# Every third dense chunk of the last stretch of a GNN layer pair, centred on the vector engine instead of on TensorE

## The chip, the cores and the metric

The kernel runs on one core of a Trainium2 chip. The metric is the time of one launch on the device, in microseconds (us). Engines are named as in the profile: PE is TensorE's matrix multiply (PEld its weight load), DVE the vector engine, ACT the scalar engine, POOL GpSimd, SP the sync engine, which issues most of the DMAs. SPq is its queue.

## The reference

There are 100,000 nodes with 64 float32 features and 25,000 edges, sorted by destination (`dst = 100000 * u**2`, so low nodes have more edges).

```
h = max(layernorm(x), 0)
x = x + gcn2(h)              # two graph convolutions with self term:
                             # agg = (segment_sum((h*inv_out)[src]*mask, dst) + h*inv_out) * inv_in
                             # h = leaky_relu(agg @ W + b, 0.01), twice
h = max(layernorm(x), 0)
x = x + edge_conv(h)         # ssp MLP on edge_attr_128 (25000 x 128) gives w, m = h[src] * w * edge_attr_64,
                             # segment mean over dst, then two ssp layers 64 x 64
return x
```

`layernorm` takes the mean from each row of 64 and divides by the root of the variance plus 1e-5. The degrees are over the edges with `src != dst`. `ssp` is softplus less log 2.

## The kernel before

The work falls into two kinds. The *edge work* handles only the rows that some edge touches: 196 tiles of 128 edges in 25 groups of eight ("octets"), in stages B, A, C and D, with gathers and scatters by indirect DMA on POOL. The *dense work* computes the first layer pair for all 100,000 rows as if no edge reached them, and stores the result to the output; POOL then overwrites the touched rows by indirect DMAs (L2473), octet by octet.

The dense work is cut in 98 chunks of 1024 rows, held as 128 partitions x 8 rows x 64 features (128x512). It is laid out in ticks `m`, three for each chunk, and each engine has its own order of steps within a tick. These orders are what matters here. For chunk `c` of tick group `c` (`m // 3 == c`):

- PE, first tick: transposes of the input of `c` into bank e0 (L1239), the first weight product of chunk `c-2` (L1288, bias L1291), the bias closing of `c-4` (L1303). Second tick: the centring product of `c`, four matmuls by a 128x128 matrix into bank d1 (L1277); transposes of `hs` of `c-1` (L1239). Third tick: second weight product of `c-3` (L1262, bias L1264).
- ACT, first tick: Ln and Exp of the variance of `c-1` (L1639, L1640), Relu of `c-4` (L1654), copy of the transposed input of `c` into `xT` (L1616), Relu of `c-2` (L1649). Second tick: Square of centred `c` (L1634), copy of the transposed `hs` of `c-1` (L1616).
- DVE, first tick: four small steps of a Newton iteration and `hs` of `c-1` (L2055 to L2063), `h2` of `c-4` (L2084), `h1T` of `c-2` (L2079). Second tick: variance of `c` (L2050). Third tick: output `ot` of `c-4` (L2090).

Bank d1 holds the centred chunk until `hs` has read it, so the centring product of `c` waits for `hs` of `c-1` (`need(pe, S["hs"], c)`). e0 is one bank too: every transpose waits until ACT has copied the transpose before.

For some chunks, the set `by_rows`, the mean is taken off on DVE instead: `dense_centre` in DVE's first tick, behind `h1T`, sums each row (L2072), scales the sum (L2073) and adds it to the input (L2074). PE's transposes and centring product and ACT's copy of the input are then left out for that chunk, and Square and `hs` read the centred rows. Before the change `by_rows` is `range(11, 64)`: 53 chunks, those that run beside the stages C and D. The centred rows go to `xT`, the same buffer that ACT's copy uses.

Chunks 64 to 97 run after the edge work, in the point `("E", 0, 0)` (the last pass; it starts with the second tick of chunk 63). SP stores chunk `c-5` in tick group `c` and then confirms, two chunks later, that a store has landed. POOL's scatter of an octet waits for `s_stored` to reach a count worked out from the octet's destinations:

```python
pool.wait_ge(S["res"], o + 1)
pool.wait_ge(s_stored, pool.value_load(chunks_due[:, o:o + 1], min_val=1, max_val=NBLK))
```

Of the kernel before, what the change touches and what calls it, by code (L numbers as in the profile page):

```python
# [5 lines left out]
ACT = mybir.ActivationFunctionType  # L6
# [7 lines left out]
P = 128  # L14
# [10 lines left out]
def need(eng, signal, count):  # L25

    if count > 0:
        eng.wait_ge(signal, count)


def gnn_kernel(nc, x, src, dst, radial, edge_h, gW1, gb1, gW2, gb2,
               sW1, sb1, sW2, sb2, sW3, sb3, sW4, sb4, out):
    N, D = x.shape
# [7 lines left out]
    W = J * D  # L41
    NBLK = -(-N // BLOCK)
# [18 lines left out]
    def nt(o):  # L61

        return min(J, T - o * J)
# [34 lines left out]
    with ExitStack() as ctx:  # L98
        def sb(name, shape, dt=F32):
            return ctx.enter_context(nc.sbuf_tensor(name, shape, dt))  # L100
# [37 lines left out]
        with ExitStack() as ph:  # L138
# [3 lines left out]
            def sem(name):  # L142
                signals.append(nc.alloc_semaphore(name))
                return signals[-1]

            bank0 = ph.enter_context(nc.psum_tensor("bank0_count", [P, 512], F32))
            given = sb("given", [EP, 2, EC], I32)
# [146 lines left out]
        with ExitStack() as ph:  # L294
# [25 lines left out]
            S = {n: sem("s1_" + n) for n in ("to", "oxc", "co", "orl", "wo", "oln", "or0", "or1", "or2", "ors", "yd")}  # L320
# [59 lines left out]
            def gathered(o, ring):  # L380

                return 16 * sum(nt2(n) for n in range(o % ring, o + 1, ring))
# [656 lines left out]
        VS, VG, VX, VOUT = 3, 5, 8, 3  # L1039
# [6 lines left out]
        thirds = {"B": 31, "AC": 6, "C": 72, "CD": 6, "D": 75}  # L1046
        parts, given = {}, 0
        for stage, count in thirds.items():
            at = [p for p in points if p[0] == stage]
            for i, point in enumerate(at):  # L1050
                upto_part = given + (i + 1) * count // len(at) - i * count // len(at)
                parts[point] = range(given, upto_part)
                given = upto_part
        parts.update({("C", k, i): range(0) for k in range(NO - 2, C_LAST) for i in range(4)})
        parts[("E", 0, 0)] = range(given, 3 * TICKS)
        assert thirds["B"] % 3 == 1
        by_rows = range(-(-thirds["B"] // 3), -(-given // 3))
        batch_of = [next(j for j, e in enumerate(BATCH_ENDS) if o < e) for o in range(NO)]
        batch_start = (0,) + BATCH_ENDS[:-1]
        hist_beat = [min(o + 6, 22 + (o - 16) // 2) for o in range(NO)]  # L1060
# [2 lines left out]
        with ExitStack() as ph:  # L1063
# [3 lines left out]
            def sem(name):  # L1067
                return ph.enter_context(nc.semaphore(name))

            e0, e1, e2, e3, fl, d1, d2, d3 = [ph.enter_context(nc.psum_tensor(f"bank2_{n}", [P, 512], F32))  # L1070
                                              for n in ("e0", "e1", "e2", "e3", "fl", "d1", "d2", "d3")]
# [5 lines left out]
            def carve(*shape):  # L1077
# [60 lines left out]
            s1T = sb("s1T", [P, W])  # L1138
            xin = sb("xin", [P, VX, W])
            xT = sb("xT", [P, W])  # L1140
            sq = sb("sq", [P, W])
            var = sb("var", [P, J])
            mean = sb("mean", [P, J])
            lr = sb("lr", [P, 6, J])
            hs = sb("hs", [P, W])
# [31 lines left out]
            S = {n: sem("s2_" + n) for n in (  # L1177
# [8 lines left out]
            def wide(col, n):  # L1186

                return col.unsqueeze(2).broadcast_to([P, n, D])
# [21 lines left out]
            def landed(o, ring, each=1):  # L1210

                return 16 * each * (o // ring + 1)
# [17 lines left out]
            with nc.Block() as block:  # L1230
                @block.tensor
                def _(pe):
# [13 lines left out]
                    def turn_edges(what, o, rows, n):  # L1246

                        need(pe, S["uc"], edge_turns[0])
                        for q in range(n // 2):
                            last = pe.transpose(d1[:, q * P:(q + 1) * P], rows[:, q * P:(q + 1) * P], ident[:])  # L1250
                        edge_turns[0] += 1
                        turned[(what, o)] = edge_turns[0]
                        last.then_inc(S["u"], 1)

                    def copied(what, o):

                        pe.wait_ge(S["tc"], turned[(what, o)])
# [13 lines left out]
                    def dense_cen(c):  # L1271
                        copied("x", c)
                        need(pe, S["hs"], c)
                        if c == by_rows.stop:
                            pe.wait_ge(S["uc"], edge_turns[0])
                        for q in range(4):
                            last = pe.matmul(d1[:, q * P:(q + 1) * P], xT[:, q * P:(q + 1) * P], center2[:],  # L1277
                                             start=True, stop=True)
                        last.then_inc(S["cen"], 1)
# [243 lines left out]
                    def step_tx(o):  # L1523
                        g = 2 * NO + o
                        pe.wait_ge(s_xs[g % VG], gathered(g))
                        if o == 0:
                            pe.wait_ge(S["hs"], by_rows.start)
                        turn_edges("xd", o, xs[:, g % VG], nt(o))

                    def step_dc(o):  # L1530
# [40 lines left out]
                    def step_w4(o):  # L1571
# [3 lines left out]
                        weigh(e3, s1T, sW4_2, 4, nt2(o)).then_inc(S["w4"], 1)  # L1575

                    step_tx(0)
                    for k in range(D_LAST):
                        if k < NO:
# [22 lines left out]
                def _(act):  # L1602
# [8 lines left out]
                    def copy(what, o, to, n):  # L1611

                        copies[0] += 1
                        assert turned[(what, o)] == copies[0]
                        act.wait_ge(S["t"], copies[0])
                        act.activation(to[:, 0:n], e0[:, 0:n], ACT.Copy).then_inc(S["tc"], 1)  # L1616
# [7 lines left out]

                    def dense_xc(c):
                        need(act, S["cen"], c)
                        if c == by_rows.stop:
                            act.wait_ge(S["hs"], c)
                        copy("x", c, xT, W)

                    def dense_sq(c):
                        act.wait_ge(S["cen"], c + 1)
                        need(act, S["var"], c)
                        act.activation(sq[:], xT[:] if c in by_rows else d1[:], ACT.Square, scale=0.125).then_inc(S["sq"], 1)  # L1634

                    def dense_r0(c):
                        act.wait_ge(S["var"], c + 1)
# [394 lines left out]
                def _(dve):  # L2032
                    steps = [0]

                    def link(ins):

                        steps[0] += 1
                        ins.then_inc(s_dve, 1)
                        dve.wait_ge(s_dve, steps[0])
# [13 lines left out]
                    def dense_hs(c):  # L2053
                        dve.wait_ge(S["r0"], c + 1)
                        dve.scalar_tensor_tensor(lr[:, 2], var[:], EPS, lr[:, 1], ALU.add, ALU.mult).then_inc(S["r1"], 1)  # L2055
                        dve.wait_ge(S["r1"], c + 1)
                        link(dve.scalar_tensor_tensor(lr[:, 3], lr[:, 2], -0.5, lr[:, 1], ALU.mult, ALU.mult))
                        dve.scalar_tensor_tensor(lr[:, 4], lr[:, 3], 1.5, lr[:, 1], ALU.add, ALU.mult).then_inc(S["rs"], 1)
                        dve.wait_ge(S["rs"], c + 1)
                        link(dve.tensor_tensor(lr[:, 5], lr[:, 4], out_scale2[:, c * J:(c + 1) * J], ALU.mult))  # L2060
                        if c > 0:
                            dve.wait_ge(S["t"], turned[("hs", c - 1)])
                        dve.scalar_tensor_tensor(hs[:].rearrange("p (j d) -> p j d", d=D),  # L2063
                                                 (xT if c in by_rows else d1)[:].rearrange("p (j d) -> p j d", d=D), 0.0,
                                                 wide(lr[:, 5], J), ALU.max, ALU.mult).then_inc(S["hs"], 1)

                    def dense_centre(c):

                        dve.wait_ge(s_xin[c % VX], landed(c, VX))
                        dve.wait_ge(S["hs"], c)  # L2070
                        rows_in, rows_to = [v.rearrange("p (j d) -> p j d", d=D) for v in (xin[:, c % VX], xT[:])]
                        link(dve.tensor_reduce(mean[:], rows_in, AX_X, ALU.add))  # L2072
                        link(dve.tensor_scalar(mean[:], mean[:], -1.0 / D, None, ALU.mult))  # L2073
                        dve.tensor_tensor(rows_to, rows_in, wide(mean[:], J), ALU.add).then_inc(S["cen"], 1)  # L2074
# [429 lines left out]
```

## Time and profile before

| | us |
|---|---|
| median of 3 runs | 1841.42 |
| lowest, highest | 1834.07, 1841.65 |
| profiled execution, its time | 1835.7 |
| its span | 1834.1 |
| PE busy | 1414.2 (77%) |
| DVE busy | 1241.9 (68%) |
| ACT busy | 838.9 (46%) |
| POOL busy | 1292.3 (70%) |
| mean granted TensorE clock | 0.889 |

The span goes from the first to the last instruction of the profiled execution. Busy times are averages over stages with different limits: what matters for a change in the last 200 us is read from the rows of these 200 us. A matmul's end in the profile is modelled. Matmuls on float32 data are recorded as two instructions of each, so that the four centring matmuls of a chunk stand as x8.

### The profile page before, as it was taken

How to read it: one execution, taken by the hardware profiler on the slowest of the kernel's cores; microseconds unless marked ns; L12 is line 12 of the kernel's file. 1: busy time of each engine (PE TensorE's matmuls, PEld its weight loads, DVE VectorE, ACT ScalarE, POOL GpSimd, SP SyncE). 2: the span in 40 equal slices, each digit the busy share in tenths (PEclk: the TensorE clock that was granted, in tenths of full speed). 3: DMA queues.
4: the chain of work that ended last, by engine and by line, in shares of the span. 5: the costliest groups of instructions: out<-in, count | busy, mean ns of one | idle time of the engine just before them, and what ended most of it. 6: DMA issues, size and time to landing. Idle time of an engine off the chain costs nothing.

```text
span 1834.1 us, 28285 instructions
## 1 busy us (share of the span) xinstructions
PE 1414.2 (77%) x9006; PEld 1119.6 (61%) x9006; DVE 1241.9 (68%) x2997; ACT 838.9 (46%) x1931; POOL 1292.3 (70%) x1211
## 2 busy tenths in 40 slices
PE   3799886567666578888877777877788887779993
PEld 1466555456555456767766666756777776657772
DVE  6999872247657856666667656975676666678883
ACT  0233334456465434444433223434565556566662
POOL 6888776578878877777357777727777567777732
PEclk9899986788798789999979889988898889889997
DMA  1222234667576347787756565855355354334431
GB/s 47 56 63 63 61 70 108 190 190 233 146 211 180 99 107 169 176 184 164 173 150 186 160 172 165 236 156 151 94 146 134 93 146 110 86 96 132 133 117 47
DMA packets 446076, 247.55 MB, mean 135 GB/s; under 512 B 363261, under 2 KB 391228, under 8 KB 445780
## 3 DMA queue, kind: packets, MB, share of 16 engines
q1 hardware_dynamic: 408168, 214.47, 42.8%
q0 software_dynamic: 37760, 31.26, 7.2%
q8 instruction: 74, 1.21, 0.3%
q14 instruction: 74, 0.61, 0.1%
HBM read 155.46 MB, written 91.69 MB: 135 GB/s over the span
## 4 chain that ended last, share of the span: by engine, by line
PE 37%; POOL 20%; issue 10%; ACT 7%; DVE 7%; DMA 1%; POOLq 0%; ACTq 0%; DVEq 0%; SPq 0%
POOL p_cio L2402 13%; POOL p_xs L2411 6%; PE bank_e L1399 5%; PE bank_fl L1388 4%; PE bank_e L1262 4%; PE bank_e L1239 3%; PE bank_d L1262 3%; PE bank_d L1277 2%; PE bank_d L1288 2%; PE bank_e L1492 2%; PE bank_e L1536 2%; PE bank_d L1250 2%; PE bank_e L1453 1%; PE bank_e L1424 1%; PE bank_e L1437 1%
## 5 line engine op out<-in xcount | busy, mean ns | idle before, releaser
L2402 POOL DMA_INDIRECT p_cio<-table_c,row_u x196 | 235.3, 1201 | 82.0 <-issue 59.4
L2411 POOL DMA_INDIRECT p_xs<-table_x,p_code_x x196 | 205.4, 1048 | 111.1 <-issue 57.3
L2473 POOL DMA_INDIRECT out_dram<-p_res,out_u x198 | 203.7, 1029 | 110.7 <-issue 61.8
L522 POOL DMA_INDIRECT p_own<-in_x_dram,p_dst_u x198 | 234.9, 1187 | 64.4 <-issue 60.0
L2411 POOL DMA_INDIRECT p_xs<-table_h,p_code_c x196 | 204.2, 1042 | 99.0 <-issue 59.4
L2411 POOL DMA_INDIRECT p_xs<-in_x_dram,src_u x196 | 203.7, 1039 | 59.7 <-issue 59.7
L620 PE MATMUL bank<-p_hot_hi,p_hot_lo 128*128 128x392 f16 x784 | 153.4, 346 | 20.9 <-DVE p_hot_hi L965 20.4
L620 PEld LDWEIGHTS bank<-p_hot_hi,p_hot_lo 128*128 128x128 f16 x784 | 76.9, 101 | 90.0 <-DVE p_hot_hi L965 34.9
L1262 PE MATMUL bank_d<-gW,p_h1T 128*128 128x128 f32 x784 | 113.4, 292 | 2.7 <-DVE p_h L2084 2.6
L1262 PEld LDWEIGHTS bank_d<-gW,p_h1T 128*128 128x128 f32 x784 | 107.2, 208 | 4.8 <-issue 4.1
L1288 PE MATMUL bank_d<-p_hsT,gW 128*128 128x512 f32 x196 | 103.6, 610 | 4.0 <-ACT p_hsT L1616 4.0
L1399 PE MATMUL bank_e<-p_y,p_seg 128*128 128x64 f32 (+1 forms) x784 | 102.7, 289 | 0.0
L1399 PEld LDWEIGHTS bank_e<-p_y,p_seg 128*128 128x128 f32 x784 | 102.2, 210 | 0.2
L2050 DVE TENSOR_REDUCE p_var<-p_sq 128x8 f32<-128x512 f32 x98 | 67.0, 683 | 45.1 <-ACT p_sq L1634 44.2
L2084 DVE SCALAR_TENSOR_TENSOR p_h<-bank_d,p_rel 128x512 f32<-128x512 f32 x98 | 67.3, 687 | 37.4 <-PE bank_d L1303 34.9
L1616 ACT ACTIVATE p_res<-bank_e 128x512 f32<-128x512 f32 (+2 forms) x75 | 44.2, 590 | 99.4 <-PE bank_e L1239 90.4
L1649 ACT ACTIVATE p_rel<-bank_d 128x512 f32<-128x512 f32 x98 | 58.2, 594 | 53.7 <-PE bank_d L1291 52.2
L1388 PE MATMUL bank_fl<-p_seg,p_y 128*128 128x100 f32 x392 | 77.4, 352 | 0.0
L1239 PE MATMUL bank_e<-ident,p_hs 128*128 128x128 f32 x392 | 66.9, 298 | 11.9 <-DVE p_hs L2063 9.2
L1303 PE MATMUL bank_d<-bias,ones 65*128 65x512 bf16 x98 | 40.0, 408 | 46.5 <-ACT p_rel L1654 46.5
L1634 ACT ACTIVATE p_sq<-p_xT 128x512 f32<-128x512 f32 x53 | 33.2, 627 | 81.7 <-DVE p_xT L2074 81.6
L1364 PE MATMUL bank_e<-p_res 128*128 128x198 f16 x196 | 25.6, 283 | 56.3 <-DVE p_res L2176 56.3
(383 smaller groups left out, 3836.0 us busy)
## 6 DMA issues: line engine op xcount, KB each, us to landing
p_seg<-seg_d SPq DMA_DIRECT2D x72, 512.0 KB, 5.3
p_xin<-in_x_dram SPq DMA_DIRECT2D x97, 256.0 KB, 3.0
out_dram<-p_ot SPq DMA_DIRECT2D x97, 256.0 KB, 2.1
p_res<-in_edge_attr_dram SPq DMA_DIRECT2D x24, 512.0 KB
p_res<-dst_rows SPq DMA_DIRECT2D x24, 512.0 KB, 6.4
seg_d<-p_seg SPq DMA_DIRECT2D x24, 512.0 KB, 6.4
table_h<-p_res SPq DMA_DIRECT2D x48, 256.0 KB, 5.8
table_x<-p_res SPq DMA_DIRECT2D x48, 256.0 KB, 2.6
```

Source lines behind the costliest of these rows:

```text
L522: pool.indirect_dma_start(own[:, o % VO, t * D:(t + 1) * D], None, x, bass.IndirectOffsetOnAxis(ap=dst_u[:, n:n + 1], axis=0), bounds_chec ...
L620: last = pe.matmul(bank[b][:, 0:HC], hot_lo[:, n % GROUP, b // 2, (b % 2) * P:(b % 2 + 1) * P], hot_hi[:, n % GROUP, b // 2, :], start=Fal ...
L1239: last = pe.transpose(e0[:, q * P:(q + 1) * P], rows[:, q * P:(q + 1) * P], ident[:])
L1262: pe.matmul(to[:, q * P:(q + 1) * P], rows[:, q * P:(q + 1) * P], w[:], start=(q == 0), stop=False, skip_group_check=True)
L1288: pe.matmul(d2[:], gW1_2[:], hsT[:], start=True, stop=False, skip_group_check=True)
L1388: last = pe.matmul(fl[:, at:at + 4 * (REPEAT // 2)].rearrange("p (r t k) -> p r t k", t=2, k=2), rows(q), seg[:, g % VS, 2 * q:2 * q + 2, ...
L1399: last = pe.matmul(e3[:, t * D:to], seg[:, g % VS, t, :], y[:, o % 2, t // 2, at:at + to - t * D], start=(t == 0), stop=False, skip_group_ ...
L2050: dve.tensor_reduce(var[:], sq[:].rearrange("p (t d) -> p t d", d=D), AX_X, ALU.add).then_inc(S["var"], 1)
L2084: dve.scalar_tensor_tensor(h2[:], d3[:], SLOPE, rel2[:], ALU.mult, ALU.add).then_inc(S["h2"], 1)
L2402: pool.indirect_dma_start(cio[:, n, :], None, table_c, bass.IndirectOffsetOnAxis(ap=row_u[:, n:n + 1], axis=0), bounds_check=last_c, oob_i ...
L2411: pool.indirect_dma_start(xs[:, g % VG, t * D:(t + 1) * D], None, table, bass.IndirectOffsetOnAxis(ap=rows[:, n:n + 1], axis=0), bounds_ch ...
L2473: pool.indirect_dma_start(out, bass.IndirectOffsetOnAxis(ap=out_u[:, n:n + 1], axis=0), res[:, n, :], None, bounds_check=last_node, oob_is ...
```

## The change

The set `by_rows` gets 11 chunks more: 66, 69, ... 96, every third of the last pass. Centred rows go to a buffer of their own, `xC`, and no longer to `xT`. With that, ACT's wait at chunk 64 (its copy into `xT` had to wait until `hs` of chunk 63 had read it) is taken out.

```diff
-        by_rows = range(-(-thirds["B"] // 3), -(-given // 3))
+        late_start = -(-given // 3)
+        by_rows = set(range(-(-thirds["B"] // 3), late_start)) | set(range(late_start + 2, NBLK, 3))
...
+            xC = sb("xC", [P, W])
...
-                        if c == by_rows.stop:
+                        if c == late_start:
                             pe.wait_ge(S["uc"], edge_turns[0])
...
-                            pe.wait_ge(S["hs"], by_rows.start)
+                            pe.wait_ge(S["hs"], min(by_rows))
...
                         need(act, S["cen"], c)
-                        if c == by_rows.stop:
-                            act.wait_ge(S["hs"], c)
                         copy("x", c, xT, W)
...
-                        act.activation(sq[:], xT[:] if c in by_rows else d1[:], ACT.Square, scale=0.125).then_inc(S["sq"], 1)
+                        act.activation(sq[:], xC[:] if c in by_rows else d1[:], ACT.Square, scale=0.125).then_inc(S["sq"], 1)
...
-                                                 (xT if c in by_rows else d1)[:].rearrange("p (j d) -> p j d", d=D), 0.0,
+                                                 (xC if c in by_rows else d1)[:].rearrange("p (j d) -> p j d", d=D), 0.0,
...
-                        rows_in, rows_to = [v.rearrange("p (j d) -> p j d", d=D) for v in (xin[:, c % VX], xT[:])]
+                        rows_in, rows_to = [v.rearrange("p (j d) -> p j d", d=D) for v in (xin[:, c % VX], xC[:])]
```

`late_start` is 64. The two conditions with it and with `min(by_rows)`, which is 11, mean what they meant before.

## Rows read from the trace of the kernel before

**Rows 1.** Busy time of each engine in 25 us of the last pass (windows).

```profile
core 0: us, PE busy (x) PEld busy (x) DVE busy (x) ACT busy (x) POOL busy (x), PEclk, DMA share, GB/s
1675.00:1700.00 25.00, 24.46 (x168) 17.36 (x166) 20.85 (x50) 16.89 (x38) 19.21 (x20) 1.00 0.41 135
```

**Rows 2.** Timeline's end: start, duration (us), engine, line, operation [idle before <-releaser].

```profile
1798.85 0.69 DVE L2063 SCALAR_TENSOR_TENSOR p_hs<-bank_d,p_lr 128x512 f32<-128x512 f32 x1
...
1807.20 0.69 DVE L2090 TENSOR_TENSOR p_ot<-p_h,p_xin 128x512 f32<-128x512 f32 x1
...
1809.12 0.98 POOL L2473 DMA_INDIRECT out_dram<-p_res,out_u  x1 [22.73 <-SPq L1852]
...
1825.85 0.98 POOL L2473 DMA_INDIRECT out_dram<-p_res,out_u  x1 [0.30 <-issue]
```

**Rows 3.** Timeline of one chunk of the last pass, `hs` to `hs`.

```profile
1723.11 0.69 DVE L2063 SCALAR_TENSOR_TENSOR p_hs<-bank_d,p_lr 128x512 f32<-128x512 f32 x1
...
1723.45 0.39 PE L1303 MATMUL bank_d<-bias,ones 65*128 65x512 bf16 x1
...
1723.88 0.69 DVE L2084 SCALAR_TENSOR_TENSOR p_h<-bank_d,p_rel 128x512 f32<-128x512 f32 x1
...
1723.95 1.13 PE L1277 MATMUL bank_d<-center,p_xT 128*128 128x128 f32 x8
...
1725.12 0.60 ACT L1634 ACTIVATE p_sq<-bank_d 128x512 f32<-128x512 f32 x1 [0.96 <-PE bank_d L1277]
...
1725.75 0.69 DVE L2050 TENSOR_REDUCE p_var<-p_sq 128x8 f32<-128x512 f32 x1 [0.58 <-ACT p_sq L1634]
...
1726.35 0.68 DVE L2090 TENSOR_TENSOR p_ot<-p_h,p_xin 128x512 f32<-128x512 f32 x1
...
1727.85 0.69 DVE L2063 SCALAR_TENSOR_TENSOR p_hs<-bank_d,p_lr 128x512 f32<-128x512 f32 x1
```

**Rows 4.** Timeline of chunk 63, centred by rows, and of 64 behind it.

```profile
1630.95 0.69 DVE L2063 SCALAR_TENSOR_TENSOR p_hs<-p_xT,p_lr 128x512 f32<-128x512 f32 x1
1631.56 0.68 DVE L2084 SCALAR_TENSOR_TENSOR p_h<-bank_d,p_rel 128x512 f32<-128x512 f32 x1
...
1632.76 0.67 DVE L2072 TENSOR_REDUCE p_mean<-p_xin 128x8 f32<-128x512 f32 x1
...
1633.46 0.32 DVE L2073 TENSOR_SCALAR p_mean<-p_mean 128x8 f32<-128x8 f32 x1
1633.81 0.69 DVE L2074 TENSOR_TENSOR p_xT<-p_xin,p_mean 128x512 f32<-128x512 f32 x1
1634.54 0.63 ACT L1634 ACTIVATE p_sq<-p_xT 128x512 f32<-128x512 f32 x1 [3.45 <-DVE p_xT L2074]
...
1635.80 0.63 PE L1239 MATMUL bank_e<-ident,p_xin 128*128 128x128 f32 x4 [2.06 <-ACT p_hsT L1616]
...
1637.30 0.69 DVE L2063 SCALAR_TENSOR_TENSOR p_hs<-p_xT,p_lr 128x512 f32<-128x512 f32 x1
...
1637.55 0.39 PE L1303 MATMUL bank_d<-bias,ones 65*128 65x512 bf16 x1
...
1638.72 1.16 PE L1277 MATMUL bank_d<-center,p_xT 128*128 128x128 f32 x8 [0.79 <-ACT p_xT L1616]
...
1642.65 0.69 DVE L2063 SCALAR_TENSOR_TENSOR p_hs<-bank_d,p_lr 128x512 f32<-128x512 f32 x1
```

**Rows 5.** Durations of the scaling step L2073, all 53 of it (min/median/max in ns).

```profile
L2073 DVE TENSOR_SCALAR p_mean<-p_mean x53: 170/172/426, 938.3 to 1633.5; 128x8 f32<-128x8 f32 x53
```

**Rows 6.** Windows of 4 us late in the kernel, columns as in rows 1.

```profile
1532.00:1536.00 4.00, 2.22 (x19) 1.75 (x16) 3.73 (x7) 3.90 (x8) 3.18 (x3) 1.00 0.13 29
...
1576.00:1580.00 4.00, 2.13 (x14) 1.16 (x12) 1.57 (x3) 3.84 (x7) 3.09 (x4) 0.99 0.78 212
1580.00:1584.00 4.00, 3.08 (x13) 2.53 (x14) 3.80 (x11) 1.56 (x4) 3.09 (x4) 0.50 0.07 24
...
1632.00:1636.00 4.00, 1.91 (x15) 1.34 (x14) 3.24 (x7) 1.20 (x3) 3.08 (x4) 1.00 0.23 79
```

## The prediction

> **What bounds the kernel now.** I read the end first, because the change touches only chunks 64 to 97. The timeline of the last 40 us shows POOL issuing its last 14 scatters back to back from 1809.12 to 1826.83, after an idle time of 22.73 us that SP's confirmation ended [rows 2]. In SP's order that confirmation stands behind the store of chunk 96, and the output of chunk 96 was finished at 1807.20 + 0.69 = 1807.89, 1.2 us ahead of POOL's start. So the dense work sets the end: POOL has over 20 us to spare up to there, and what comes after (14 scatters, then 7.3 us to the end of the span) follows at a fixed distance. A microsecond lost or won in chunks 64 to 96 is one at the end.
>
> Next the windows of the last pass: in 25 us PE is busy 24.46 and DVE 20.85, with the clock at full, 2.4 GHz [rows 1]. By that view PE is the bound at 98%, and giving PE's work to DVE looks good. The timeline of a single chunk says otherwise. From `hs` to `hs` it is 4.74 us [rows 3], and over the 33 chunks from `hs` of 64 at 1642.65 to `hs` of 97 at 1798.85 it is 156.20 / 33 = 4.73 us each [rows 2, 4]. Within it everything hangs on one string: `hs` ends at 1723.80, the centring product starts at 1723.95 (it needs bank d1, which `hs` has just left), Square at 1725.12, the variance at 1725.75, the output step behind it on DVE at 1726.35, the small steps, `hs` again at 1727.85 [rows 3]. Each starts within about 0.15 us of the one before. PE is the second bound, and just under the first: its bias closing L1303 ends at 1723.84, 0.11 before the centring product starts [rows 3]. So two limits nearly coincide: a ring through PE, ACT and DVE of 4.73 us, and PE's own work of 24.46 / 25 x 4.73 = 4.63 us. Relief for PE alone can give at most 0.1 us a chunk while the ring stays.
>
> **The change part by part.**
>
> *Centring by rows, 11 chunks.* It takes the product out of the ring and puts the three steps of `dense_centre` in, but on DVE behind `h2` of `c-4` and `h1T` of `c-2`, which were beside the ring until now. They ran while PE centred. The trace has exactly this case once in the last pass, chunk 63: `hs` of 62 starts at 1630.95, `h2` at 1631.56, the row sum at 1632.76, the scaling at 1633.46, the subtraction at 1633.81, Square at 1634.54, `hs` at 1637.30, which makes 6.35 us [rows 4]. The scaling took 0.32 there against a median of 0.172 [rows 5], so the same ring with the median is 6.20. From sum start to subtraction start it is 1.05 us in chunk 63; over all 53 chunks it is either 0.91 or some 1.06, and in stage D, beside the same scatters on POOL, mostly the longer. I take 6.30. The ring grows by 6.30 - 4.73 = 1.57 us; the bounds are 1.47 and 1.62. `h2` could start later than in chunk 63, since behind two full chunks PE ends L1303 late (0.77 us after the start of `hs` [rows 3], against 0.61 in chunk 63 [rows 4]). But the chunk in question has no input transposes ahead of L1288 on PE (they take 0.63 [rows 4], less their overlap with the next product), and 0.16 of that is enough, so I keep 0.61. 11 x 1.57 = 17.3 us (16.2 to 17.8).
>
> *What PE and ACT lose in work* (transposes, product, copy of these chunks) is worth nothing on the ring: in chunk 63 PE stands idle for 2.06 us before its next transposes [rows 4], waiting for ACT's copy of `hs`, which is queued behind the late Square. Those transposes and what follows them on PE end at 1637.55 + 0.39 = 1637.94, just as `hs` ends at 1637.99 [rows 4]. So the next chunk's product is not held up at full clock, but has no slack either, and that chunk takes the old 4.73.
>
> *The wait taken out at chunk 64.* `hs` of 63 to `hs` of 64 is 5.35 us [rows 4], 0.62 more than the others. ACT's copy into `xT` waited for `hs` and the product for the copy; the transposes were ready since 1636.43. With `xC` the copy runs under `hs`, and the product goes as in any chunk. Gain 0.62 us, once. For chunks 11 to 63 the new buffer changes no wait: DVE writes and reads it in its own order, and nothing else used `xT` there. The changed conditions (64, 11) wait for the same counts as before. SP's loads run three chunks ahead and its queue gets nothing new; its stores wait for later outputs, and POOL behind them has its 22.73 us of idle time before the last gate [rows 2].
>
> *The clock.* In the last pass it stays at full because PE never rests. Each new chunk by rows gives PE an idle stretch of 2.06 us as in chunk 63. Before the last pass, such stretches are often followed by a fall to 1.2 GHz: 1576 to 1580 has PE busy 2.13 of 4 us, and the next 4 us run at 0.50; after 1532 to 1536 (2.22) and 1632 to 1636, which is chunk 63 itself (1.91), it holds [rows 6]. Of the 16 windows of 4 us between 1400 and 1640 with PE busy under 2.35, 11 contain a fall or have one in the next window. The falls last some 3.5 us, a few 7 or 10. Half the clock for 3.5 us costs PE 1.75 us of work, and PE has no slack in the two full chunks behind. Part of a fall can lie in the idle stretch itself, so I take 1.6 us for each. As to their number, I take half of the 11 chunks, 5.5: fewer than 11 in 16, since chunk 63 had none and the work around is denser. 5.5 x 1.6 = 8.8 us; the ends are 0 and 11 x 1.75 = 19.3.
>
> The Trainium skill ("TensorE: Matmul & The Clock Gate", section "HAM oscillation — how this bites in real kernels") sets the harm at idle gaps of PE longer than any that the change makes. By that rule the clock term would be zero; the falls after gaps of 1.8 to 2.6 us in this trace speak against it, and the trace decides.
>
> *The sum:* 17.3 - 0.6 + 8.8 = +25.5 us. Against the profiled execution (1835.7, span 1834.1) that is 1861.2. The median shown is 5.7 above that execution, and runs lie at either end of 1834 to 1842, so I name a value between: 1862 us.
>
> **The rivals.**
>
> 1. *The ring lengthens, but the clock holds.* For it: chunk 63, with the same idle stretch, at full clock throughout [rows 6]. Against it: 11 falls after 16 such windows. It gives +16.7 us: 1852 to 1858.
>
> 2. *PE really is the bound, and the ring gives way: faster.* For it: PE at 98%, DVE at 83% [rows 1]. If only busy time counted, three chunks would need on DVE 3 x 20.85 / 25 x 4.73 = 11.8 us and 1.6 for the centring, 13.4 in all, against 14.2 now; PE, relieved of some 1.5, would need less. That is 11 x 0.8 + 0.6 = 9.4 us less: about 1826 against the profiled execution, 1832 against the median. It needs DVE to do the centring in its idle time, 0.58 us before each variance and some 0.2 elsewhere, instead of between `h1T` and Square. It decides from the point where a chunk by rows takes less than 4.73 from `hs` to `hs`. Against it: chunk 63 took 6.35 with all its inputs there, and DVE's order leaves no other place.
>
> 3. *The lengthened ring is given back in part.* The full chunk behind one by rows could be shorter than 4.73 with PE rested. The ring's own members forbid more than the 0.1 between L1303 and the product: 22 x 0.1 = 2.2 us, so at least +14 at full clock. To reach "no change", some 15 us would have to come from elsewhere; the only candidate is that the end is POOL's after all, and its 22.73 us of idle time would have to be no wait on the dense work. Price then: 0.
>
> **How the numbers follow.** Forecast, longer ring and some falls of the clock (three to eight): 0.50, 1853 to 1869. Ring with two falls or fewer: 0.30, 1850 to 1858. Falls in nearly every chunk, or longer ones: 0.09, 1868 to 1880. Faster by rival 2: 0.06. Little or no change: 0.05. Range: 1849 to 1874. It takes in the bounds of the ring (16.2 to 17.8), falls from none to about ten, and the spread of the runs. I leave out the faster and unchanged cases and the worst of the clock. 0.5% (9 us) is about what a measurement of this kernel can tell from no change. All forms of the longer ring lie beyond it: slower 0.89, within 0.05, faster 0.06.
>
> **What the changed profile would show.** The steps L2072 to L2074 stand 64 times instead of 53, the last 11 between 1650 and the end. `hs` to `hs` is 6.2 to 6.35 us for chunks 66, 69, ... and 4.73 for the others, except where the clock fell; 63 to 64 is 4.73. PE's share of busy time in the last pass falls from 98% to under 85%, with an idle stretch of 2 us before the input transposes of 67, 70, ... In windows of the last pass the granted clock falls to 0.50 for some 3.5 us at about half of these places, and the chunks there take 1.5 us longer. POOL's idle time before its last gate grows by the whole loss. The prediction is wrong if the chunks by rows show less than 5.5 us (the ring is not what I read), if the clock never falls or falls each time (then 1852 or 1872), or if POOL's last scatter does not move with `hs` of 97.

## The result, and the profile after

The changed kernel takes 1860.39 us (median of 4 runs, 1857.91 to 1861.89), the kernel before 1838.8 (4 runs, 1834.07 to 1841.65). The ratio is 1.0122, with a 95% interval of 1.0101 to 1.0143: some 22 us slower. The forecast was 1862, with a range of 1849 to 1874. The profiled execution of the changed kernel took 1861.13 us, its span is 1859.3.

Line numbers of PE and of ACT's copies are two higher than before (L1239 is L1241, L1277 is L1279, L1303 is L1305, L1616 is L1618); DVE's are the same.

The windows of the last pass, as in [rows 1]: over the same 25 us, and over 200 us.

```profile
core 0: us, PE busy (x) PEld busy (x) DVE busy (x) ACT busy (x) POOL busy (x), PEclk, DMA share, GB/s
...
1675.00:1700.00 25.00, 20.42 (x125) 13.92 (x125) 19.87 (x45) 12.81 (x29) 19.18 (x20) 0.93 0.37 118
...
1625.00:1825.00 200.00, 168.13 (x998) 113.17 (x996) 158.79 (x362) 109.50 (x242) 101.69 (x99) 0.91 0.32 105
```

PE is relieved, as meant: 20.42 of 25 us. DVE is no busier (19.87 against 20.85), although it has more to do for each chunk: there are fewer chunks in the 25 us. And the clock, full before, is 0.93.

The timeline's end, as in [rows 2]:

```profile
1829.39 0.68 DVE L2090 TENSOR_TENSOR p_ot<-p_h,p_xin 128x512 f32<-128x512 f32 x1
1832.43 0.69 DVE L2090 TENSOR_TENSOR p_ot<-p_h,p_xin 128x512 f32<-128x512 f32 x1
1834.35 0.98 POOL L2473 DMA_INDIRECT out_dram<-p_res,out_u  x1 [27.24 <-SPq L1852]
...
1851.11 0.98 POOL L2473 DMA_INDIRECT out_dram<-p_res,out_u  x1 [0.30 <-issue]
```

`hs` of 97 starts at 1823.86 there, against 1798.85: +25.0. POOL's first of the last 14 scatters is at 1834.35, against 1809.12: +25.2. The span grew by 25.2. So everything passed through to the end unhidden; POOL only waits longer in all (27.24 instead of 22.73 before this gate, the rest before earlier ones: in the page, its idle time ahead of these scatters is 137.9 us against 110.7 before).

The first chunk by rows and the one behind it, as in [rows 3, 4]:

```profile
1645.22 0.69 DVE L2063 SCALAR_TENSOR_TENSOR p_hs<-bank_d,p_lr 128x512 f32<-128x512 f32 x1
...
1645.83 0.68 DVE L2084 SCALAR_TENSOR_TENSOR p_h<-bank_d,p_rel 128x512 f32<-128x512 f32 x1
...
1647.02 0.68 DVE L2072 TENSOR_REDUCE p_mean<-p_xin 128x8 f32<-128x512 f32 x1
...
1647.73 0.17 DVE L2073 TENSOR_SCALAR p_mean<-p_mean 128x8 f32<-128x8 f32 x1
1647.94 0.69 DVE L2074 TENSOR_TENSOR p_xC<-p_xin,p_mean 128x512 f32<-128x512 f32 x1
1648.66 0.63 ACT L1634 ACTIVATE p_sq<-p_xC 128x512 f32<-128x512 f32 x1 [2.84 <-DVE p_xC L2074]
...
1649.92 0.94 PE L1241 MATMUL bank_e<-ident,p_xin 128*128 128x128 f32 x4 [1.92 <-ACT p_hsT L1618]
...
1650.65 1.91 PE L1290 MATMUL bank_d<-p_hsT,gW 128*128 128x512 f32 x2
...
1651.43 0.69 DVE L2063 SCALAR_TENSOR_TENSOR p_hs<-p_xC,p_lr 128x512 f32<-128x512 f32 x1
...
1653.03 0.61 PE L1305 MATMUL bank_d<-bias,ones 65*128 65x512 bf16 x1
...
1653.43 1.10 PE L1279 MATMUL bank_d<-center,p_xT 128*128 128x128 f32 x8
...
1657.30 0.69 DVE L2063 SCALAR_TENSOR_TENSOR p_hs<-bank_d,p_lr 128x512 f32<-128x512 f32 x1
```

`hs` to `hs` is 6.21 us for chunk 66 and 5.87 for chunk 67. In chunk 66 the string is that of chunk 63 [rows 4], less the slow scaling step. In chunk 67 something new is seen: PE comes back from 1.92 us of rest, and its next instructions take longer (the transposes 0.94 us against the 0.63 of [rows 4], the first weight product L1290 1.91 against 1.02). The closing L1305 ends 1.5 us after `hs` has ended instead of with it, and the centring product starts at 1653.43, 2.00 us after the start of `hs`; before it was 0.84 [rows 3]. The first weight product in the kernel before, behind chunk 63:

```profile
1636.26 1.02 PE L1288 MATMUL bank_d<-p_hsT,gW 128*128 128x512 f32 x2
```

Windows of half a microsecond of the changed kernel show the clock:

```profile
1649.00:1649.50 0.50, 0.00 (x0) 0.00 (x0) 0.17 (x1) 0.50 (x2) 0.50 (x1) 1.00 0.01 0
1649.50:1650.00 0.50, 0.08 (x1) 0.11 (x2) 0.50 (x2) 0.28 (x1) 0.20 (x2) 1.00 0.00 0
1650.00:1650.50 0.50, 0.50 (x4) 0.50 (x5) 0.50 (x2) 0.42 (x3) 0.50 (x1) 0.60 0.17 60
1650.50:1651.00 0.50, 0.50 (x3) 0.49 (x2) 0.44 (x3) 0.50 (x3) 0.35 (x1) 0.50 0.00 0
1653.00:1653.50 0.50, 0.50 (x3) 0.38 (x3) 0.00 (x0) 0.36 (x1) 0.42 (x1) 0.50 0.72 270
1653.50:1654.00 0.50, 0.50 (x6) 0.50 (x5) 0.32 (x1) 0.23 (x1) 0.27 (x1) 0.99 0.07 22
```

Here it fell to 1.2 GHz about 0.2 us after PE took up work again, and came back some 3.4 us later. These are all `hs` to `hs` intervals of the last pass, read from the starts of L2063, and for each chunk by rows the start of the fall, read from the granted clock in windows of 0.1 us or less, in us from the moment when PE took up work again behind its rest (minus: before it):

```
chunk by rows      66   69   72   75   78   81   84   87   90   93   96
hs(c-1) to hs(c)  6.21 6.20 6.20 6.21 6.21 6.19 6.20 6.21 6.20 6.20 6.20
hs(c) to hs(c+1)  5.87 5.88 5.86 5.84 5.65 4.74 5.78 5.87 5.88 5.87 5.85
next              4.73 4.73 4.73 4.74 4.73 4.73 4.73 4.73 4.73 4.74  -
start of the fall 0.18 0.43 0.69 0.97 1.24 none -.29 0.06 0.33 0.58 0.84
```

The sum from 64 to 97 is 183.37 us against 156.20: 11 x 1.47 = 16.2 for the ring and 11.0 for ten falls of the clock, 1.10 each in the mean. The fall with the latest start (1.24) and the one with the earliest (-0.29) cost the least, 0.92 and 1.05 us.

### The profile page after: what moved, and what is told of

It is laid out like the page before. It is cut to its first block, busy times and chain, and to the rows that moved or that the text cites. A ratio compares the mean times of both kernels' runs of the same rounds, so it can differ in the third digit from the quotient of the medians.

```text
span 1859.3 us, 28021 instructions
## 1 busy us (share of the span) xinstructions
PE 1409.1 (76%) x8874; PEld 1104.9 (59%) x8874; DVE 1257.5 (68%) x3030; ACT 834.4 (45%) x1920; POOL 1295.2 (70%) x1211
## 4 chain that ended last, share of the span: by engine, by line
PE 29%; POOL 23%; issue 12%; DVE 9%; ACT 7%; DMA 1%; POOLq 0%; DVEq 0%; ACTq 0%; SPq 0%
POOL p_cio L2402 13%; POOL p_xs L2411 10%; PE bank_e L1401 4%; PE bank_fl L1390 4%; PE bank_e L1264 3%; PE bank_e L1241 2%; PE bank_d L1264 2%; PE bank_d L1290 2%; PE bank_e L1494 2%; PE bank_e L1538 2%; PE bank_d L1252 1%; PE bank_d L1279 1%; DVE p_h1T L2079 1%; DVE p_mean L2072 1%; PE bank_e L1455 1%
## 5 line engine op out<-in xcount | busy, mean ns | idle before, releaser
L2473 POOL DMA_INDIRECT out_dram<-p_res,out_u x198 | 203.3, 1027 | 137.9 <-SPq L1852 76.0
L620 PE MATMUL bank<-p_hot_hi,p_hot_lo 128*128 128x392 f16 x784 | 150.8, 341 | 21.1 <-DVE p_hot_hi L965 20.6
L620 PEld LDWEIGHTS bank<-p_hot_hi,p_hot_lo 128*128 128x128 f16 x784 | 76.1, 101 | 88.7 <-DVE p_hot_hi L965 35.2
L1264 PE MATMUL bank_d<-gW,p_h1T 128*128 128x128 f32 x784 | 113.5, 291 | 2.9 <-DVE p_h L2084 2.5
L1290 PE MATMUL bank_d<-p_hsT,gW 128*128 128x512 f32 x196 | 110.3, 646 | 4.4 <-ACT p_hsT L1618 4.4
L1264 PEld LDWEIGHTS bank_d<-gW,p_h1T 128*128 128x128 f32 x784 | 106.2, 206 | 7.5 <-issue 6.7
L1634 ACT ACTIVATE p_sq<-p_xC 128x512 f32<-128x512 f32 x64 | 40.1, 627 | 111.6 <-DVE p_xC L2074 111.5
L1618 ACT ACTIVATE p_res<-bank_e 128x512 f32<-128x512 f32 (+2 forms) x75 | 44.2, 589 | 100.4 <-PE bank_e L1241 91.9
L1241 PE MATMUL bank_e<-ident,p_hs 128*128 128x128 f32 x392 | 67.2, 299 | 16.0 <-DVE p_hs L2063 12.5
L1305 PE MATMUL bank_d<-bias,ones 65*128 65x512 bf16 x98 | 42.2, 431 | 46.5 <-ACT p_rel L1654 46.5
L1293 PEld LDWEIGHTS bank_d<-ioT,b_diag 64*128 64x128 bf16 x392 | 23.4, 99 | 82.4 <-issue 82.4
```

Of the source, the lines that this page charges most:

```text
L620: last = pe.matmul(bank[b][:, 0:HC], hot_lo[:, n % GROUP, b // 2, (b % 2) * P:(b % 2 + 1) * P], hot_hi[:, n % GROUP, b // 2, :], start=Fal ...
L1241: last = pe.transpose(e0[:, q * P:(q + 1) * P], rows[:, q * P:(q + 1) * P], ident[:])
L1264: pe.matmul(to[:, q * P:(q + 1) * P], rows[:, q * P:(q + 1) * P], w[:], start=(q == 0), stop=False, skip_group_check=True)
L1290: pe.matmul(d2[:], gW1_2[:], hsT[:], start=True, stop=False, skip_group_check=True)
L2473: pool.indirect_dma_start(out, bass.IndirectOffsetOnAxis(ap=out_u[:, n:n + 1], axis=0), res[:, n, :], None, bounds_check=last_node, oob_is ...
```

## The experiments

Each edit is against the changed kernel. The table gives the time against the kernel before that ran on the same chip, and the length of the last pass in the profile, from `hs` of 64 to `hs` of 97, which is free of the spread that the earlier stages bring (in the profiles of kernels that do the same up to there, `hs` of 64 starts anywhere between 1637.8 and 1648.8). From `hs` of 97 to the end of the span it is 35.2 to 35.5 us in every profile, so what a profiled execution gained or lost is in the start of the pass and in its length.

| kernel | median, us | before, us | ratio, 95% interval | hs 64 to 97, us |
|---|---|---|---|---|
| before | | | | 156.20 |
| changed | 1860.39 | 1838.8 | 1.0122 (1.0101 to 1.0143) | 183.37 |
| buffer only | 1838.06 | 1838.13 | 1.0002 (0.9981 to 1.0023) | 156.21 |
| PE filled, 8 products | 1854.84 | 1838.13 | 1.0102 (1.0070 to 1.0135) | 172.38 |
| PE filled, 3 products | 1847.37 (one run) | 1839.05 | | 172.50 |
| centring first | 1854.48 | 1838.13 | 1.0106 (1.0075 to 1.0137) | 177.29 |
| every sixth | 1848.59 | 1839.05 | 1.0063 (1.0039 to 1.0087) | 170.63 |
| centred ahead | 1828.18 | 1838.13 | 0.9953 (0.9936 to 0.9971) | 147.29 |
| centred ahead, one step fused | 1825.69 | 1839.05 | 0.9926 (0.9897 to 0.9955) | 147.22 |

### The buffer and the removed wait alone

```diff
-        by_rows = set(range(-(-thirds["B"] // 3), late_start)) | set(range(late_start + 2, NBLK, 3))
+        by_rows = set(range(-(-thirds["B"] // 3), late_start))
```

> The changed kernel with by_rows as it was (11 to 63), so that only the new buffer and the wait taken out at chunk 64 are left. Theory (the loss is the longer ring and the clock): 0.7 us faster than before, that is within the spread; hs of 63 to hs of 64 is 4.7 us against 5.35, all later chunks 4.73. Rival (the buffer, or its place in memory, slows the DVE steps): slower than before by several us, with longer steps L2072 to L2074.

Measured: no difference in the time, within 0.2% either way. In the profile the interval from `hs` of 63 to `hs` of 64 is 4.69 instead of 5.35, all later ones 4.73 or 4.74. The wait was worth the 0.66 us, and the buffer costs nothing. The whole loss belongs to the 11 chunks.

### PE kept busy in its idle stretch

```diff
                             elif 0 <= c - 3 < NBLK:
                                 dense_w2(c - 3)
+                                if c >= late_start and c in by_rows:
+                                    for q in range(8):
+                                        pe.matmul(d1[:, 0:P], ident[:], center2[:], start=True, stop=True)
```

> The changed kernel, and behind the second weight product in each of the 11 chunks by rows PE does 8 more products of 128x128 into the free bank d1 (their result is used by nothing). They fill some 1.8 of the 2.06 us in which PE stood idle. Theory (the 5.87 us of the chunk behind is the fallen clock): no fall in the last pass, the chunks by rows stay at 6.2, those behind come down from 5.87 to 4.73, 10 x 1.1 = 11 us faster than the changed kernel, about 15 us slower than before. Rival (something in the queues' order holds up the chunk behind): it stays at 5.8, and the time at that of the changed kernel or above, since PE has more to do.

PE in the timeline of this kernel, chunk 66 and the product of 67 (its `hs` lines are L2066):

```profile
1653.55 0.69 DVE L2066 SCALAR_TENSOR_TENSOR p_hs<-bank_d,p_lr 128x512 f32<-128x512 f32 x1
...
1656.17 1.95 PE L1327 MATMUL bank_d<-center,ident 128*128 128x128 f32 x16
...
1658.25 0.63 PE L1241 MATMUL bank_e<-ident,p_xin 128*128 128x128 f32 x4
...
1659.75 0.69 DVE L2066 SCALAR_TENSOR_TENSOR p_hs<-p_xC,p_lr 128x512 f32<-128x512 f32 x1
...
1660.59 1.13 PE L1279 MATMUL bank_d<-center,p_xT 128*128 128x128 f32 x8 [0.20 <-DVE p_hs L2066]
```

The useless products take the place of the rest, and with them the clock stays full from 1640 to 1800. All chunks behind are at 4.73 or 4.74; the 11 by rows stay at 6.20 or 6.21. The pass is 183.37 - 172.38 = 11.0 us shorter than in the changed kernel, although PE has more to do, and the order of the queues is the same: the longer chunk behind was the clock. What is left, 172.38 - 156.20 = 16.2 us, is the ring. The whole time fell by less than 11 us (the ratio from 1.0122 to 1.0102, with intervals that overlap), so by itself it tells nothing here; the profiled execution had its `hs` of 64 at 1648.8, 8 us later than that of the changed kernel (1640.49), so in that execution the difference lies in the stretch ahead of the change.

### The same with three products

```diff
-                                    for q in range(8):
+                                    for q in range(3):
```

> As the filled kernel, but with 3 products instead of 8: some 0.7 us of PE's 2.06 idle, 1.35 stay. Theory (a fall needs a long rest, and 1.4 us was seldom enough in the stages before): few or no falls, chunks behind at 4.73, and the time of the filled kernel. Rival (any pause brings the clock down): 10 falls as in the changed kernel, chunks behind at 5.8.

Timed once, so its time of 1847.37 us tells little: `hs` of 64 was early in it, at 1637.8. The three products stand in the records with 0.83 us, and PE's rest goes from 1.92 to 1.25 us:

```profile
1660.79 0.83 PE L1327 MATMUL bank_d<-center,ident 128*128 128x128 f32 x6
1662.87 0.63 PE L1241 MATMUL bank_e<-ident,p_xin 128*128 128x128 f32 x4 [1.25 <-ACT p_hsT L1621]
```

No fall here either: the chunks behind are at 4.73 to 4.75, and the pass takes 172.50 us. Its windows show the clock:

```profile
core 0: us, PE busy (x) PEld busy (x) DVE busy (x) ACT busy (x) POOL busy (x), PEclk, DMA share, GB/s
1640.00:1800.00 160.00, 139.01 (x918) 98.15 (x916) 134.09 (x308) 93.01 (x206) 87.00 (x86) 1.00 0.36 115
```

That is most of the pass in one window. PE is busy 87% of it, not much above the 84% of the changed kernel, and yet the clock stays at 1.00. What differs is the rest: 1.92 us came with a fall 10 times in 11, 1.25 us never in 11. Its length alone does not decide, though: the rest of 2.06 or 2.07 us of chunk 63 [rows 4] stands in eight of the nine profiles of this case, and none of the eight shows a fall with it.

### The centring ahead of the two other steps on DVE

```diff
                                 if 0 <= c - 1 < NBLK:
                                     dense_hs(c - 1)
+                                if c > late_start and c in by_rows:
+                                    dense_centre(c)
                                 if 0 <= c - 4 < NBLK:
                                     dense_h2(c - 4)
                                 if 0 <= c - 2 < NBLK:
                                     dense_h1(c - 2)
-                                if c in by_rows:
+                                if c <= late_start and c in by_rows:
                                     dense_centre(c)
```

> The changed kernel with the three centring steps on DVE ahead of h2 and h1T in the 11 chunks of the last pass. Theory (the ring is made longer by DVE's order: h2 and h1T stand between hs and the centring): Square starts 1.2 us earlier, but the variance then waits for h2 and h1T on DVE, so a chunk by rows takes about 5.55 instead of 6.20 us. PE's idle stretch shrinks to about 1.4 us and the clock should fall seldom or never: 7 us from the order and up to 11 from the clock, about 8 us slower than before. Rival (DVE's work itself is the bound, whatever the order): 6.2 stays, and the time of the changed kernel.

Half of this held. Chunks by rows take 5.62 us (5.62 to 5.81) instead of 6.20, so the order on DVE was worth 0.6 us of the 1.47. But eight of the 11 chunks behind have a fall, and with it they take 5.95 to 6.18 (the three without are at 4.73):

```profile
1665.14 0.69 DVE L2063 SCALAR_TENSOR_TENSOR p_hs<-bank_d,p_lr 128x512 f32<-128x512 f32 x1
1665.88 0.66 PE L1241 MATMUL bank_e<-ident,p_hs 128*128 128x128 f32 x4 [0.45 <-DVE p_hs L2063]
1665.93 0.69 DVE L2072 TENSOR_REDUCE p_mean<-p_xin 128x8 f32<-128x512 f32 x1
...
1667.47 0.68 DVE L2084 SCALAR_TENSOR_TENSOR p_h<-bank_d,p_rel 128x512 f32<-128x512 f32 x1
...
1668.07 0.68 DVE L2079 SCALAR_TENSOR_TENSOR p_h1T<-bank_d,p_rel 128x512 f32<-128x512 f32 x1
1668.30 1.83 PE L1264 MATMUL bank_d<-gW,p_h1T 128*128 128x128 f32 x8 [1.76 <-DVE p_h L2084]
```

The idle stretch has not shrunk, it has moved: the second weight product (L1264) waits for bank d3, which `h2` has to read, and `h2` now starts 2.33 us after `hs` instead of 0.61. PE rests for 1.76 us ahead of L1264, and most of that product already runs at the low clock (1.83 us against 1.13 in the changed kernel). A work moved ahead on one engine delayed what another waited for. I had not followed `h2` into PE's queue. The pass adds up from the intervals: the chunks by rows are 10.0 us over those of before, the eight falls cost 11.1 (ten cost 11.0 in the changed kernel), and 156.20 + 21.1 = 177.3. The median is 16.4 us above that of before, where I had expected 8.

### Every sixth chunk

```diff
-        by_rows = set(range(-(-thirds["B"] // 3), late_start)) | set(range(late_start + 2, NBLK, 3))
+        by_rows = set(range(-(-thirds["B"] // 3), late_start)) | set(range(late_start + 2, NBLK, 6))
```

> The changed kernel with every sixth chunk of the last pass by rows (66, 72, ... 96: 6 instead of 11). Theory (a fixed price for each: 1.47 us of ring and 1.14 us where the clock falls behind it): 6 x 1.47 = 8.8 and 5 or 6 falls x 1.14 = 6.3, less 0.7 for the wait: 14 us slower than before. If the falls come only where the idle stretches follow each other every 17 us, there are few here: 8 to 10 us slower.

Six chunks by rows at 6.20 or 6.21, five of the six behind them with a fall (5.88, 5.81, 5.89, 5.88, 5.82; one at 4.74). With the prices of the changed kernel, 156.20 + 6 x 1.47 + 5 x 1.10 = 170.5 us, measured 170.63. The prices add up chunk by chunk, and the falls don't need a pattern that repeats every 17 us. It is the profile that decides this. The whole time cannot: by the ratio it is 11.6 us slower than before (7.2 to 16.0), by the medians 9.5, where I had expected 14, and 8 to 10 if the falls had needed that pattern.

### Centred ahead, off the ring

The row sum of chunk `c` goes to chunk `c-2` and the subtraction, with the scaling in the same instruction, to chunk `c-1`, both to the place ahead of the variance where DVE waits for Square. Square of `c` waits for a signal of its own; the count `cen` is only kept going.

```diff
                                 if c in by_rows:
-                                    dense_centre(c)
+                                    if c < late_start:
+                                        dense_centre(c)
+                                    else:
+                                        dve.sem_inc(S["cen"], 1)
+                                if c + 1 > late_start and c + 1 in by_rows:
+                                    early_centre(c + 1)
+                                if c + 2 > late_start and c + 2 in by_rows:
+                                    early_sum(c + 2)
...
+                    def early_sum(c):
+                        dve.wait_ge(s_xin[c % VX], landed(c, VX))
+                        dve.tensor_reduce(mean[:], xin[:, c % VX].rearrange("p (j d) -> p j d", d=D), AX_X,
+                                          ALU.add).then_inc(S["xm"], 1)
+
+                    def early_centre(c):
+                        n = len([k for k in by_rows if late_start <= k <= c])
+                        dve.wait_ge(S["xm"], n)
+                        dve.scalar_tensor_tensor(xC[:].rearrange("p (j d) -> p j d", d=D), wide(mean[:], J), -1.0 / D,
+                                                 xin[:, c % VX].rearrange("p (j d) -> p j d", d=D),
+                                                 ALU.mult, ALU.add).then_inc(S["xc"], 1)
...
                     def dense_sq(c):
-                        act.wait_ge(S["cen"], c + 1)
+                        if c >= late_start and c in by_rows:
+                            act.wait_ge(S["xc"], len([k for k in by_rows if late_start <= k <= c]))
+                        else:
+                            act.wait_ge(S["cen"], c + 1)
```

> The 11 chunks of the last pass are centred ahead: the row sum two chunks early and scaling with subtraction (now one step) one chunk early, each put where DVE waits for Square (0.58 us idle before the variance), with signals of their own. Theory (only work on the ring costs): each of the two steps runs over its gap by about 0.13 us, and the chunk itself needs neither product nor centring between hs and hs, so it takes DVE's own 3.95 to 4.1 instead of 4.73. Per three chunks 0.4 to 0.5 us less than before, with PE idle too short for a fall: 5 to 6 us faster than before in all. Rival (DVE has no room left, or the clock falls as PE has less to do): no faster than before, 0 to 10 us slower.

The timeline, from the early subtraction for a chunk by rows to its Square, and windows of the same kernel:

```profile
1667.86 0.68 DVE L2087 SCALAR_TENSOR_TENSOR p_xC<-p_mean,p_xin 128x512 f32<-128x512 f32 x1
...
1668.55 0.69 DVE L2053 TENSOR_REDUCE p_var<-p_sq 128x8 f32<-128x512 f32 x1
...
1670.65 0.69 DVE L2066 SCALAR_TENSOR_TENSOR p_hs<-bank_d,p_lr 128x512 f32<-128x512 f32 x1
...
1671.15 0.62 ACT L1637 ACTIVATE p_sq<-p_xC 128x512 f32<-128x512 f32 x1
```

```profile
1650.00:1675.00 25.00, 23.75 (x158) 16.31 (x156) 23.83 (x56) 17.29 (x39) 17.42 (x17) 1.00 0.40 132
```

Square of the chunk by rows now starts while `hs` of the chunk before is still being made. The interval for such a chunk is 3.89 us (3.88 to 3.97), those of its two neighbours 4.76 and 4.73: 13.38 for three against 14.19 before. I had allowed 0.13 more for each of the two early steps; they cost 0.03 and nothing, so they fit the gap better than reckoned. 11 x 0.81 = 8.9 us, and 156.20 - 147.29 = 8.9. The kernel is faster than before by 0.47% (0.29% to 0.64%), more than the 5 to 6 us that I had expected. DVE is busy 95% and PE 95%, with the clock at full. Two things changed here at once, the place of the two steps and the fusing of scaling and subtraction. The fusing alone was not tried in these chunks; in chunk 63, where it was (next experiment), it is worth 0.34 us, so it does not account for the way from 6.20 to 3.89.

### And one step fused in the earlier chunks

```diff
-                        link(dve.tensor_scalar(mean[:], mean[:], -1.0 / D, None, ALU.mult))
-                        dve.tensor_tensor(rows_to, rows_in, wide(mean[:], J), ALU.add).then_inc(S["cen"], 1)
+                        dve.scalar_tensor_tensor(rows_to, wide(mean[:], J), -1.0 / D, rows_in, ALU.mult,
+                                                 ALU.add).then_inc(S["cen"], 1)
```

This is on top of the kernel before it.

> The kernel that centres its 11 late chunks ahead, and in chunks 11 to 63 the scaling and the subtraction are one DVE instruction too (0.69 us instead of 0.17 + 0.69 and the wait between them, 0.24 to 0.39 us less in each of 53 chunks, 15 us of DVE time). Theory (in stages C and D DVE is on the path in part of the time): a third or so of that arrives, 2 to 6 us faster than without it, 11 to 15 us faster than before. Rival (these stages wait for POOL's gathers or for PE): no more than the 9 us of the kernel without it.

1825.69 us, 0.9926 of before (0.9897 to 0.9955), the fastest kernel here. Its interval overlaps that of the version without the fused step, so what the fusing adds is not told from nothing. Chunk 63, the last of the fused ones, went from 6.35 to 6.01 us from `hs` to `hs`. How much of this arrives at the end from the 52 chunks before it, which run beside the edge work, is not shown.

## Why the prediction was right, point by point

- *The dense work sets the end.* Right: `hs` of 97 +25.0, POOL's last scatters +25.2, span +25.2. But its sign on POOL was wrong as written: the idle time before the last gate did not grow by the whole loss, only by 4.5 us (22.73 to 27.24). It is the idle time before all of these scatters that grew, by 27.2 us.
- *The ring, 1.57 us for each chunk by rows (1.47 to 1.62).* Right in its mechanism, at the low bound in size: 6.20, so 1.47 and 16.2 us instead of 17.3. All 11 intervals are within 0.02 of each other. The short scaling (0.17) was the rule here; I had followed the one chunk of the last pass and stage D, where it is often the long one. The argument on `h2` held: it starts 0.61 after `hs`.
- *PE's and ACT's relief is worth nothing.* Right: PE went from 98% busy to 84%, and the chunks by rows got longer. Rival 2, which took PE's 98% for the bound, fell with it. The experiment with the centring done ahead shows what is true in it. It does what the rival needed, the centring in DVE's idle time, and takes 13.38 us for three chunks, where the rival's sum by busy time was 13.4: relief for PE does pay once the centring leaves the ring.
- *The wait at chunk 64, 0.62 us.* Measured 0.66.
- *The clock: 5.5 falls of 1.6 us, 8.8 us.* The sum was near (11.0), both factors were off, and their errors partly cancel. There were ten falls, each of 1.10 us on the path in the mean. By their number this is the branch "falls in nearly every chunk", which had a chance of 0.09 and 1868 to 1880 us; the time came out in the main branch only because each fall cost less. One fall more and the prediction's own sign of being wrong would have held. The number was drawn from falls in other stages and from one chunk without a fall, chunk 63; it was too low. The rest without a fall is as long as the others: its chunk, 81, has PE at rest for 1.92 us too (from the ends in the timeline, 1731.78 to 1733.71), and the window is

```profile
1732.00:1736.00 4.00, 2.14 (x11) 1.01 (x11) 3.16 (x9) 3.04 (x7) 3.09 (x4) 1.00 0.23 81
```

  What sets it apart is its place in the row of starts above: from rest to rest the fall comes later, 0.18, 0.43, 0.69, 0.97, 1.24 us from the restart, then comes the rest without a fall, and the next starts at -0.29 and moves on again. No run here shows why.

  The price was too high because PE is not wholly without slack: the work from the input transposes to the closing takes 3.72 us instead of 2.14, 1.58 more, close to the 1.6. But in chunk 66 the transposes begin 4.70 us after `hs`, so at full clock the closing would have ended 0.63 after the start of the next `hs`, 0.21 ahead of the product's old start at 0.84; and the product's record begins 0.21 ahead of the closing's modelled end. That accounts for the 0.42 between 1.58 and the 1.16 by which the product of chunk 67 is late.
- *The Trainium skill's rule* ("TensorE: Matmul & The Clock Gate", section "HAM oscillation — how this bites in real kernels") put the harm at longer rests of PE than these. Ten falls with rests of 1.92 us speak against it here, and the two filled kernels show that the rests were the cause.
- *Rival 1* (clock holds) would have given 1852 to 1858; the kernel filled with products is that rival made real, with 172.4 us for the pass. *Rival 3* (some 0.1 us given back in each full chunk): they stayed at 4.73.

The forecast of 1862 against 1860.39 is closer than its terms deserve. The last pass from `hs` of 64 on grew by 27.2 us, less the 0.66 gained at chunk 64: 26.5, one more than the sum of 25.5, the ring 1.1 too high and the clock 2.2 too low. The medians are only 21.6 us apart, and the interval of the ratio says 18.6 to 26.3. The stages before spread from run to run by more than that difference of 5 us. The base was luck too: from the median shown, 1841.42, the same sum gives 1866.9. I had set the forecast near the profiled execution; a fourth run of the kernel before then brought its median down to 1838.8.

## What to carry to other kernels

An engine at 98% need not be the one to relieve: follow one period of the steady state instruction by instruction, and see whether what you move leaves the ring or only changes the engine on it. Work moved to another engine should go where that engine waits, ahead of time and with a buffer and a signal of its own: the same 11 chunks cost 22 us behind two other steps and gained 9 when done one and two chunks early. And relief for TensorE that comes as one rest in each period can cost clock (11.0 us here, where it saved nothing); look for who has to run right after it.

## What the runs showed of the hardware

- A rest of TensorE of 1.92 us in the last pass came with a fall of the granted clock from 2.4 to 1.2 GHz in 10 of 11 cases, and in 5 of 6 in the kernel with every sixth chunk, for 3.4 us each time; a rest of 1.76 to 1.95 us, in the kernel with the centring first, in 8 of 11; one of 1.25 us in none of 11. The rest of 2.06 or 2.07 us of chunk 63, longer than these, had none in eight profiles. So these rests give no threshold; why single rests pass without a fall stays open.
- In the changed kernel a fall starts between 0.29 us before TensorE takes up work again and 1.24 us after; in the kernel with the centring first between 0.37 before and 1.37 after. So it is the work behind the rest that pays.
- Eight matrix products that compute nothing made the pass 11.0 us shorter, by keeping the clock up.
- Where the clock stays at full, the last pass repeats to 0.01 us from chunk to chunk and from run to run (4.73 or 4.74 in all 33 intervals of the kernel before and of the one with the buffer only), while the start of `hs` of 64 differs by 11 us between the profiles of kernels that do the same up to there: that spread comes from the stages before. For a change with a local effect the profile's own interval is the sharper measure.
